# Attention and mixture of experts on 8 cores: another order of head, tail and experts, relus and the choice in PSUM, eight idle products

## The chip, the cores and the metric

One Trainium2 chip, 8 cores. Every core runs the same program on its own slice of the input. The metric is the device time of the slowest core in microseconds; lower is better. Engines are named as in the profile: PE (TensorE), DVE (VectorE), ACT (ScalarE), POOL (GpSimd) and SP (SyncE, which here only issues transfers).

## The reference, cut to what matters

The input x is 8 x 1024 x 128. One layer of masked attention with 4 heads, and then a mixture of 8 experts of which each row uses 2:

```python
def gnn(x):                                   # x is layernorm(x) of the layer's input
    q, k, v = x @ Wq.T + bq, x @ Wk.T + bk, x @ Wv.T + bv      # 4 heads of 32
    scores = clip(q @ k.T / sqrt(32), -10, 10)                 # 1024 x 1024 a head
    scores = where(adj == 0, -10, scores)
    attn = softmax(scores over each chunk of 128 keys)         # 8 chunks, each its own sum
    out = (attn @ v, summed over the chunks) @ Wo.T + bo + x
    return layernorm(out) * gamma + beta

def ffn(x):
    logits = x @ Wg + bg + bias
    vals, idx = top_k(logits, 2)
    combine = one_hot(idx) weighted by softmax(vals)           # rows x 8
    h = relu(x @ W1[e] + b1[e])                                # 8 experts, 256 wide
    return sum over e of combine[:, e] * (h @ W2[e] + b2[e])

x = x + gnn(layernorm(x)); x = x + ffn(layernorm(x))
```

## The kernel before, in words

Each core takes one of the 8 batch entries. All work is written out by hand, engine by engine, with semaphores between them; each engine's queue runs in the order of the code, and no planner reorders anything. The precision of fp32 is kept by splitting an operand into an upper part (of type fp32r) and a lower part, the rest, and adding products of the parts.

**Head.** SP loads x, adjacency parts `adj(0)` to `adj(3)` and W1. DVE normalises x, PE turns it (`turn_x`) and projects Q and K of the first 512 rows. ACT writes the upper part (`upper_part`, L671), DVE the lower (`lower_part`, L835). `turn_heads` spreads the heads into four stacks, copied by ACT and DVE (`copy_stack`). The second half of K and of Q takes another way: SP writes the parts to DRAM and reads them back as `stack_k` and `stack_q` (`stack_end`, L260 and L265). An adjacency part becomes a bound by one DVE operation (`make_bound`, L855); there are 8, each for two score steps. Before the first product PE runs `WARM_UP` idle products of the identity.

**Attention** is a loop of 16 score steps (two halves of 512 queries times 8 chunks of keys). In a step PE makes scores of two pairs of heads (`scores`, L476), DVE clips each pair against the bound (`clip`, L867), ACT takes the exponential (L688). Two steps later PE makes the sums (`sums`, L486) and the context (`context`, L496); ACT makes the reciprocal by a logarithm and an exponential (`ln_sums` L695, `one_over_sums` L701); three steps later DVE multiplies (`normalise`, L882) and POOL adds (`add_context`, L339). Between its additions POOL splits the pieces of W2 (`weight_parts`, L344 and L346), as SP brings them (`load_w2`); W1 was split before. The end of the first half of the rows (out projection, residual, norms, `turn_x2`, `gates`) runs inside steps 11 to 17.

**Choice.** `choose(c, i)` is a chain of small DVE steps for half c: logits, pairwise comparison with ties, rank, the two that are kept, their softmax. ACT makes the one exponential in it (`exp_difference`). PE turns the result (`turn_comb`, L528); ACT copies it. The weights of experts 0 and 1 are spread over the partitions by PE (`spread_weight`, L602, into a PSUM bank), those of experts 2 to 7 by a transfer through DRAM (`spread_weights`, L293 and L298).

**Experts.** There are 16, n = 0 to 15: 8 experts times 2 halves of rows. For each, `up(n)` is six PE products (L587) into the two banks `sc[n % 2]`, ACT takes the relu (L765), DVE multiplies it by the spread weight (`weighted`, L1059), ACT writes the upper part of the product (`upper_hidden`, L773), POOL (L421) the lower; its second 128 hidden units are DVE's (L1067) from n = 7 on. `down(n)` is six PE products (L623, L626) into one bank that gathers all experts of a half. The loop over n issues `up(n+1)` and then `down(n-2)`; what else belongs to the second half of the rows (`turn_x2(1)`, `gates(1)`, `choose(1, ...)`, `turn_comb(1)`) is put into it at fixed n.

Before, the relu goes to a tile in SBUF, so that `up(n)` waits only for relu(n-2). The tiles of the choice all lie in SBUF.

## Time and profile before

| | us |
|---|---|
| median of 3 runs (lowest, highest) | 155.8 (154.32, 157.1) |
| profiled execution | 155.98 |
| its span, slowest core (core 2) | 154.2 |
| spans of the 8 cores | 149.2 to 154.2 |
| busy on core 2: PE | 131.3 (85%) |
| busy on core 2: DVE | 125.5 (81%) |
| busy on core 2: ACT | 102.9 (67%) |
| busy on core 2: POOL | 85.8 (56%) |

The time of the execution is longer than the span since it takes in what lies around the first and the last instruction. A busy share is an average over the stages named above. In the timelines a line merges instructions of one kind that follow each other: its first number is the start of the first, the second the time to the end of the last, xN their count. Brackets hold the idle time of the engine ahead of it and what ended it. Numbers of lines refer to the kernel before.

### The profile page before, as it was taken

How to read it: one execution, taken by the hardware profiler on the slowest of the kernel's cores; microseconds unless marked ns; L12 is line 12 of the kernel's file. 1: busy time of each engine (PE TensorE's matmuls, PEld its weight loads, DVE VectorE, ACT ScalarE, POOL GpSimd, SP SyncE). 2: the span in 40 equal slices, each digit the busy share in tenths (PEclk: the TensorE clock that was granted, in tenths of full speed). 3: DMA queues.
4: the chain of work that ended last, by engine and by line, in shares of the span. 5: the costliest groups of instructions: out<-in, count | busy, mean ns of one | idle time of the engine just before them, and what ended most of it. 6: DMA issues, size and time to landing. Idle time of an engine off the chain costs nothing.

```text
span 154.2 us, 2131 instructions; the slowest of 8 cores (149.2 to 154.2 us)
## 1 busy us (share of the span) xinstructions
PE 131.3 (85%) x670; PEld 74.6 (48%) x670; DVE 125.5 (81%) x218; ACT 102.9 (67%) x166; POOL 85.8 (56%) x79
## 2 busy tenths in 40 slices
PE   5976899929999997996599969898978889999951
PEld 5954664222342332532112646465765557878640
DVE  1388899729599999999995582999999977999960
ACT  3125589944598896886488545779747699687711
POOL 7200999401775398935734242668996576636730
PEclk9999999975899999999959999999999999999985
DMA  4999313895999100000000000870000008600001
GB/s 89 225 288 333 141 60 134 187 245 201 215 210 348 47 0 0 2 0 0 4 0 0 0 2 9 166 242 0 0 2 0 0 25 206 254 0 0 2 0 68
DMA packets 6555, 14.29 MB, mean 93 GB/s; under 512 B 752, under 2 KB 1408, under 8 KB 6416
## 3 DMA queue, kind: packets, MB, share of 16 engines
q1 hardware_dynamic: 6256, 13.68, 30.9%
q10 hardware_dynamic: 288, 0.48, 1.9%
q8 instruction: 5, 0.08, 0.2%
q14 instruction: 6, 0.05, 0.1%
HBM read 12.55 MB, written 1.61 MB: 92 GB/s over the span
## 4 chain that ended last, share of the span: by engine, by line
PE 34%; DVE 23%; DMA 14%; issue 14%; POOL 7%; ACT 5%; SPq 2%; ACTq 0%; DVEq 0%; POOLq 0%
DVE clipped L867 7%; DMA adj<-in_adj 7%; PE scores L587 6%; POOL hid_lo L421 6%; PE pden L486 5%; DMA stack_k<-qk_parts 5%; PE pctx L496 5%; PE scores L476 4%; PE pden L623 3%; DVE weighted L1059 3%; DVE st L894 2%; DMA qk_parts<-k_hi 2%; PE pden L626 2%; DVE part_ctx L882 2%; ACT rden L701 1%
## 5 line engine op out<-in xcount | busy, mean ns | idle before, releaser
L421 POOL TENSOR_TENSOR hid_lo<-weighted,hid_hi 128x512 fp32r<-128x512 f32 x23 | 34.4, 1509 | 18.4 <-ACT hid_hi L773 18.4
L688 ACT ACTIVATE probs<-clipped 128x1024 f32<-128x1024 f32 x32 | 33.6, 1053 | 15.5 <-DVE clipped L867 15.4
L867 DVE SCALAR_TENSOR_TENSOR clipped<-scores,adj 128x1024 f32<-128x1024 f32 x32 | 37.7, 1213 | 6.3 <-PE scores L476 5.4
L339 POOL TENSOR_TENSOR ctxs<-ctxs,part_ctx 128x512 f32<-128x512 f32 x14 | 19.7, 1408 | 25.5 <-DVE part_ctx L882 25.3
L476 PE MATMUL scores<-stack_q,stack_k 128*128 128x512 f32 x64 | 22.5, 455 | 8.3 <-DVE clipped L867 4.6
L1059 DVE TENSOR_TENSOR weighted<-relu,spread 128x512 f32<-128x512 f32 x24 | 26.4, 1145 | 0.8 <-DMA spread<-comb_rows_dram 0.8
L773 ACT ACTIVATE hid_hi<-weighted 128x512 fp32r<-128x512 f32 x32 | 19.1, 632 | 6.8 <-DVE weighted L1059 6.6
L476 PEld LDWEIGHTS scores<-stack_q,stack_k 128*128 128x128 f32 x64 | 11.0, 201 | 24.3 <-DVE clipped L867 15.8
L765 ACT ACTIVATE relu<-scores,consts 128x512 f32<-128x512 f32 x32 | 20.2, 684 | 2.8 <-PE scores L587 2.8
L486 PE MATMUL pden<-probs,ones 128*32 128x512 f32 x128 | 18.8, 661 | 0.3 <-ACT lnden L695 0.3
L496 PE MATMUL pctx<-probs,v 128*32 128x512 f32 x128 | 18.4, 650 | 0.0
L587 PE MATMUL scores<-x_hi,w_hi 128*128 128x512 f32 x32 | 13.1, 409 | 0.0
L587 PE MATMUL scores<-x_lo,w_hi 128*128 128x512 f32 x32 | 12.7, 396 | 0.0
L587 PE MATMUL scores<-x_hi,w_lo 128*128 128x512 f32 x32 | 12.6, 395 | 0.0
L346 POOL TENSOR_TENSOR w_lo<-w_raw,w_hi 128x512 fp32r<-128x512 f32 x8 | 10.6, 1330 | 0.7
L882 DVE TENSOR_TENSOR part_ctx<-pctx,rden 128x512 f32<-128x512 f32 x14 | 9.5, 682 | 1.1 <-issue 1.1
L701 ACT ACTIVATE rden<-lnden 128x512 f32<-128x512 f32 x16 | 9.9, 620 | 0.1
L496 PEld LDWEIGHTS pctx<-probs,v 128*32 128x32 f32 x128 | 4.3, 118 | 11.3 <-issue 10.1
L695 ACT ACTIVATE lnden<-pden 128x512 f32<-128x512 f32 x16 | 9.3, 583 | 0.5 <-PE pden L486 0.5
L626 PE MATMUL pctx<-hid_lo,w_hi 128*128 128x512 f32 x16 | 6.7, 439 | 2.5 <-POOL hid_lo L421 2.5
L534 PE MATMUL misc<-ident 128*128 128x128 f32 x44 | 7.2, 340 | 1.6 <-POOL ident L367 1.6
L1067 DVE TENSOR_TENSOR hid_lo<-weighted,hid_hi 128x512 fp32r<-128x512 f32 x9 | 7.8, 875 | 0.2 <-ACT hid_hi L773 0.2
(160 smaller groups left out, 202.9 us busy)
## 6 DMA issues: line engine op xcount, KB each, us to landing
adj<-in_adj SPq DMA_DIRECT2D x8, 512.0 KB, 10.7
spread<-comb_rows_dram SPq DMA_DIRECT2D x12, 256.0 KB, 6.0
w_raw<-in_w SPq DMA_DIRECT2D x1, 1024.0 KB, 13.9
stack_k<-qk_parts SPq DMA_DIRECT2D x4, 256.0 KB, 4.6
w_raw<-in_w SPq DMA_DIRECT2D x4, 256.0 KB, 9.5
stack_q<-qk_parts SPq DMA_DIRECT2D x4, 256.0 KB, 4.7
xall<-in_x SPq DMA_DIRECT2D x2, 256.0 KB, 6.0
out_dram<-lnden SPq DMA_DIRECT2D x4, 128.0 KB, 3.4
```

Of the source, the lines that this page charges most:

```text
L339: pool.tensor_tensor(ctxs[qc][:, :], ctxs[qc][:, :], part_ctx[g % 2][:, :], ALU.add).then_inc(s_add, 1)
L421: pool.tensor_tensor(hid[n % HIDS][1][:, k, :], act_m[n % HIDS][:, k, :], hid[n % HIDS][0][:, k, :].bitcast(F32), ALU.subtract).then_inc(( ...
L476: q = pe.matmul(sc[pair][:, i, :], stack[1][:, h, P * k:P * (k + 1)], stack[0][:, h, QC * qc:QC * (qc + 1)], start=True, stop=True)
L486: q = pe.matmul(pden[DH * h:DH * (h + 1), :], ones[:, :], probs[g % 3][:, h, :], start=True, stop=True)
L496: q = pe.matmul(pctx[g % 2][DH * h:DH * (h + 1), :], v[:, k, DH * h:DH * (h + 1)], probs[g % 3][:, h, :], start=True, stop=True)
L587: q = pe.matmul(sc[n % 2][:, k, :], w[:, e, cols], x[:, :], start=(at == 0), stop=(at == 2))
L688: act.activation(probs[g % 3][:, heads, :], clipped[g % 2][:, heads, :], ACT.Exp, scale=CLIP / HALF)\
L765: act.activation(act_r[n % 2][:, k, :], sc[n % 2][:, k, :], ACT.Relu, bias=b1[:, e * HC + k:e * HC + k + 1]).then_inc(s_relu, 1)
L773: act.activation(hid[n % HIDS][0][:, k, :], act_m[n % HIDS][:, k, :], ACT.Copy).then_inc(s_hh, 1)
L867: dve.scalar_tensor_tensor(out=clipped[g % 2][:, heads, :], in0=sc[pair][:, :, :], scalar=-HALF, in1=bound[:, qc, k, :].unsqueeze(1).to_br ...
L882: dve.tensor_tensor(out[:, :], pctx[g % 2][:, :], rden[g % 2][:, :], ALU.mult).then_inc(s_pc, 1)
L1059: dve.tensor_tensor(act_m[n % HIDS][:, k, :], act_r[n % 2][:, k, :], weight, ALU.mult)\
```

## The change

- Head: three idle products less. On DVE the lower parts of Q and K come ahead of the bounds; only bound 0 is made in the head, and the others at steps 0, 1, 2, 5, 7, 9 and 10 (before: bounds 0 and 1 in the head, the others at 2, 4, 6, 7, 9 and 10). `scores(0, 0)` is issued ahead of `turn_heads(1, 1)`, and the projection of K's second half ahead of `scores(0, 1)`, into the bank `pctx[0]`.
- SP: it waits until all four `stack_k` loads have landed before it issues `adj(4)`; `w2(2)` and `w2(3)` are loaded ahead of `adj(6)` and `adj(7)`.
- Attention: four idle products after the context of steps 13 and 14.
- Tail: `turn_x2(0)` and `copy_x2(0)` one step earlier; `sums(15)` and `context(15)` after `up(0)`; the second half of `up(2)` after the spread weights.
- Choice: its large tiles lie in the PSUM bank `misc`. Instructions of DVE that have one operand there read the logits from a copy in it, so there is one step more (13).
- Experts: for all but experts 0 and 1 of a half the relu is written over the scores in their bank. `up(n)` then waits, half by half, for `weighted(n-2)`. Residual, norms, x2, gates, choice and comb of the second half of rows are at other n.

The diff, with less of its context:

```diff
--- before.py
+++ after.py
@@ -46,20 +46,22 @@
 ...
 STACK_LOADS = 4
-WARM_UP = 22
+WARM_UP = 19
+KEEP_WARM, KEEP_WARM_AT = 4, (13, 14)
 TOP_K = 2
 ...
 TINY = 1e-37
-BEFORE_EXP, AFTER_EXP, TOP_STEPS = 5, 6, 12
+BEFORE_EXP, TOP_STEPS = 6, 13
 ...
 SPLIT_W2 = (5, 6, 11, 14)
-BOUND_AT = (2, 4, 6, 7, 9, 10)
+RELU_IN_PSUM = (*range(2, E), *range(E + 2, NQ * E))
+BOUND_AT = (0, 1, 2, 5, 7, 9, 10)
 LAG_PV, LAG_LN, LAG_INV, LAG_NORM = 2, 2, 2, 3
@@ -120,9 +122,6 @@
 ...
         logit = sb("logit", [P, TC, E])
-
-        before = x2[:, 0:TC // 2, :].rearrange("p n (a e f) -> p (n a) e f", e=E, f=E)
-        rank = sb("rank", [P, TC, E])
         chosen = sb("chosen", [P, TC, E])
@@ -156,6 +155,9 @@
 ...
         misc = ctx.enter_context(nc.psum_tensor("misc", [P, QC], F32))
+
+        logit_bank, rank, kept = (misc[:, TC * E * n:TC * E * (n + 1)].rearrange("p (n e) -> p n e", n=TC) for n in (1, 2, 3))
+        before = misc[:, TC * E * 4:TC * E * (4 + E)].rearrange("p (n e f) -> p n e f", e=E, f=E)
@@ -228,6 +230,10 @@
 ...
+        def relu_of(n, k):
+
+            return (sc if n in RELU_IN_PSUM else act_r)[n % 2][:, k, :]
+
         def wait_lower(engine, n, k):
@@ -275,14 +281,16 @@
 ...
             stack_end(1, 3, s_stk)
+            sp.wait_ge(s_stk, STACK_LOADS * 16)
             load_adj(4)
 ...
             stack_end(0, 4, s_stq)
-            for i in range(5, ADJ_LOADS):
-                load_adj(i)
+            load_adj(5)
             load_w2(2)
             load_w2(3)
+            for i in range(6, ADJ_LOADS):
+                load_adj(i)
             sp.dma_start(b2_raw[:, :], t["b2"]).then_inc(s_b2, 16)
@@ -422,7 +430,7 @@
 ...
             for n in range(NQ * E):
-                if n == 3:
+                if n == 5:
                     lower_x2()
@@ -528,10 +536,13 @@
 ...
+            def keep_warm(count):
+
+                for i in range(count):
+                    pe.matmul(misc[:, 0:P], ident[:, :], ident[:, :], start=True, stop=True)
+
             pe.wait_ge(s_ident, 1)
-            for i in range(WARM_UP):
-
-                pe.matmul(misc[:, 0:P], ident[:, :], ident[:, :], start=True, stop=True)
+            keep_warm(WARM_UP)
             turn_x(0)
@@ -545,47 +556,55 @@
 ...
             turn_heads(0, 1)
+            scores(0, 0)
             pe.wait_ge(s_Te, 2)
 ...
             turn_heads(1, 1)
-            for i in range(G + LAG_PV):
+            project(1, 1, pctx[0])
+            scores(0, 1)
+            for i in range(1, G + LAG_PV):
                 if i < G:
 ...
                     scores(i, 1)
-                if i == 0:
-                    project(1, 1, misc)
                 if i == 1:
                     project_v(0, pctx[1])
+                    pe.wait_ge(s_lo, 3)
                     project_v(1, pctx[0])
 ...
                     project(0, 1, misc)
-                if i >= LAG_PV:
+                if LAG_PV <= i <= G:
                     sums(i - LAG_PV)
 ...
                     out_project(0)
-                if i == 16:
+                if i in KEEP_WARM_AT:
+                    pe.wait_ge(s_res, 1)
+                    keep_warm(KEEP_WARM)
+                if i == 15:
                     turn_x2(0)
 ...
-            def up(n):
+            def up(n, halves=range(HC)):
                 c, e = divmod(n, E)
 ...
                         pe.wait_ge(s_c, 2 * G)
-                if n >= 2:
+                if n >= 2 and n - 2 not in RELU_IN_PSUM:
                     pe.wait_ge(s_relu, HC * (n - 1))
 ...
                 w_hi, w_lo = w_parts[0]
-                for k in range(HC):
+                for k in halves:
+                    if n - 2 in RELU_IN_PSUM:
+                        pe.wait_ge(s_m, HC * (n - 2) + k + 1)
                     cols = slice(P * k, P * (k + 1))
 ...
                         q = pe.matmul(sc[n % 2][:, k, :], w[:, e, cols], x[:, :], start=(at == 0), stop=(at == 2))
-                q.then_inc(s_up, 1)
+                if k == HC - 1:
+                    q.then_inc(s_up, 1)
@@ -628,27 +647,32 @@
 ...
             up(0)
+            sums(G - 1)
+            context(G - 1)
             up(1)
             turn_comb(0)
-            up(2)
+            up(2, (0,))
             for e in range(SPREAD_PE):
                 spread_weight(0, e)
+            up(2, (1,))
             out_project(1)
 ...
                     up(n + 1)
-                if n == 4:
-                    turn_x2(1)
-                if E <= n < E + SPREAD_PE:
-                    spread_weight(1, n - E)
+                if n == 6:
+                    gates(1)
+                if n == E:
+                    turn_comb(1)
+                if n == E + 1:
+                    spread_weight(1, 1)
                 if n >= 2:
                     down(n - 2)
-                if n == 4:
-                    gates(1)
-                if n == E - 1:
-                    turn_comb(1)
+                if n == 5:
+                    turn_x2(1)
+                if n == E:
+                    spread_weight(1, 0)
@@ -733,27 +757,28 @@
 ...
             copy_stack(1, 2)
+            upper_part(1, 1, pctx[0], 3)
             for i in range(G + LAG_INV):
 ...
                     exp(i, 0)
-                if i == 0:
-                    upper_part(1, 1, misc, 3)
                 if i == 1:
 ...
                     ln_sums(i - LAG_LN)
+                if i == 15:
+                    one_over_sums(i - LAG_INV)
                 if i < G:
 ...
                     upper_part(0, 1, misc, 6)
-                if i >= LAG_INV:
+                if i == 15:
+                    copy_x2(0)
+                elif i >= LAG_INV:
                     one_over_sums(i - LAG_INV)
-                if i == 16:
-                    copy_x2(0)
             exp_difference(0)
@@ -762,7 +787,7 @@
 ...
                 for k in range(HC):
-                    act.activation(act_r[n % 2][:, k, :], sc[n % 2][:, k, :], ACT.Relu,
+                    act.activation(relu_of(n, k), sc[n % 2][:, k, :], ACT.Relu,
                                    bias=b1[:, e * HC + k:e * HC + k + 1]).then_inc(s_relu, 1)
@@ -789,20 +814,20 @@
 ...
                     copy_y(0)
-                if n == 4:
+                if n == 6:
                     copy_x2(1)
+                if n == E:
+                    copy_comb(1)
                 upper_hidden(n - 1)
-                if n == E - 1:
-                    copy_comb(1)
                 if n == 1:
 ...
                     relu(n + 1)
-                if n == 2:
+                if n == 3:
                     rstd_of(mv3[:, :, :], rstd3[:, :], s_mv3, 2, s_eps3, s_r3)
+                if n == 7:
+                    exp_difference(1)
                 if n == 5:
-                    exp_difference(1)
-                if n == E - 2:
                     copy_x1()
@@ -940,41 +965,41 @@
 ...
-                steps_before = (0, 1, 1, 2, 3, 4, 6, 7, 8, 9, 10, 11)[i]
+                steps_before = (0, 0, 2, 2, 3, 4, 5, 7, 8, 9, 10, 11, 12)[i]
                 if c + i > 0:
 ...
                 pairs = [P, TC, E, E]
-                mine, other = logit[:, :, :].unsqueeze(3).to_broadcast(pairs), logit[:, :, :].unsqueeze(2).to_broadcast(pairs)
-                if i == 0:
+                if i < 2:
                     dve.wait_ge(s_g, c + 1)
                     dve.wait_ge(s_gb, 1)
-                    q = dve.tensor_tensor(logit[:, :, :], misc[:, 0:TC * E].rearrange("p (n e) -> p n e", n=TC),
+                    q = dve.tensor_tensor((logit[:, :, :], logit_bank)[i], misc[:, 0:TC * E].rearrange("p (n e) -> p n e", n=TC),
                                           gate_bias[:, :].unsqueeze(1).to_broadcast([P, TC, E]), ALU.add)
-                elif i == 1:
-                    q = dve.tensor_tensor(before, other, mine, ALU.subtract)
                 elif i == 2:
+                    q = dve.tensor_tensor(before, logit_bank.unsqueeze(2).to_broadcast(pairs),
+                                          logit[:, :, :].unsqueeze(3).to_broadcast(pairs), ALU.subtract)
+                elif i == 3:
                     q = dve.tensor_reduce(top[:, 0, :], logit[:, :, :], axis=AX.X, op=ALU.max)
-                elif i == 3:
+                elif i == 4:
                     dve.wait_ge(s_ties, 2)
                     q = dve.tensor_tensor(before, before, ties[:, :, :].unsqueeze(1).to_broadcast(pairs), ALU.is_gt)
-                elif i == 4:
-                    q = dve.tensor_tensor(chosen[:, :, :], logit[:, :, :], per_expert(top[:, 0, :]), ALU.subtract)
                 elif i == 5:
-                    q = dve.tensor_reduce(rank[:, :, :], before, axis=AX.X, op=ALU.add)
+                    q = dve.tensor_tensor(chosen[:, :, :], logit_bank, per_expert(top[:, 0, :]), ALU.subtract)
                 elif i == 6:
+                    q = dve.tensor_reduce(rank, before, axis=AX.X, op=ALU.add)
+                elif i == 7:
                     dve.wait_ge(s_d2, c + 1)
-                    q = dve.scalar_tensor_tensor(out=chosen[:, :, :], in0=rank[:, :, :], scalar=float(TOP_K),
-                                                 in1=chosen[:, :, :], op0=ALU.is_lt, op1=ALU.mult)
-                elif i == 7:
-                    q = dve.tensor_reduce(top[:, 1, :], chosen[:, :, :], axis=AX.X, op=ALU.add)
+                    q = dve.scalar_tensor_tensor(out=kept, in0=rank, scalar=float(TOP_K), in1=chosen[:, :, :],
+                                                 op0=ALU.is_lt, op1=ALU.mult)
                 elif i == 8:
+                    q = dve.tensor_reduce(top[:, 1, :], kept, axis=AX.X, op=ALU.add)
+                elif i == 9:
                     q = dve.reciprocal(top[:, 1, :], top[:, 1, :])
-                elif i == 9:
+                elif i == 10:
                     dve.wait_ge(s_zero, 1)
 ...
                         dve.wait_ge(s_cTT, 1)
-                    q = dve.tensor_tensor(comb, chosen[:, :, :], per_expert(top[:, 1, :]), ALU.mult)
-                elif i == 10:
+                    q = dve.tensor_tensor(comb, kept, per_expert(top[:, 1, :]), ALU.mult)
+                elif i == 11:
                     q = dve.tensor_scalar(comb2[:, :, 0:E].bitcast(F32R), comb, 1.0, None, ALU.mult)
@@ -1000,20 +1025,20 @@
 ...
             norm1(1)
+            dve.wait_ge(s_consts, 16)
+            lower_part(0, 0, pctx[0], 1)
             make_bound(0)
-            make_bound(1)
-            dve.wait_ge(s_consts, 16)
+            lower_part(1, 0, sc[1][:, 0, :], 2)
+            copy_stack(0, 1)
+            copy_stack(1, 1)
             dve.wait_ge(s_rows, 16)
-            lower_part(0, 0, pctx[0], 1)
-            lower_part(1, 0, sc[1][:, 0, :], 2)
             output_bias()
-            for h in (1, 3):
-                for which in range(2):
-                    copy_stack(which, h)
+            copy_stack(0, 3)
+            copy_stack(1, 3)
             for i in range(G):
                 clip(i, 0)
-                if i == 1:
-                    lower_part(1, 1, misc, 3)
+                if i == 0:
+                    lower_part(1, 1, pctx[0], 3)
                 if i == 3:
@@ -1022,7 +1047,7 @@
 ...
                 if i in BOUND_AT:
-                    make_bound(2 + BOUND_AT.index(i))
+                    make_bound(1 + BOUND_AT.index(i))
                 if i == 12:
@@ -1056,7 +1081,7 @@
 ...
                 dve.wait_ge(s_relu, HC * n + k + 1)
-                dve.tensor_tensor(act_m[n % HIDS][:, k, :], act_r[n % 2][:, k, :], weight, ALU.mult)\
+                dve.tensor_tensor(act_m[n % HIDS][:, k, :], relu_of(n, k), weight, ALU.mult)\
                     .then_inc(s_m, 1)
@@ -1067,7 +1092,6 @@
 ...
-            residual(1)
             for n in range(NQ * E + 1):
@@ -1075,17 +1099,19 @@
 ...
                 if n == 0:
+                    residual(1)
                     stats2(1)
 ...
                     centre(1)
+                if n == 2:
                     norm2()
                     stats3(1)
-                if n == 2:
+                if n == 3:
                     norm3(1)
-                if n == 4:
+                if n == 6:
                     for step in range(BEFORE_EXP):
                         choose(1, step)
-                if n == 5:
+                if n == 7:
                     for step in range(BEFORE_EXP, TOP_STEPS):
```

## Rows read from the trace of the kernel before

**Rows 1.** Core spans and mean granted clock of each core.

```profile
core 2: 154.2 us, clock 0.951
...
core 7: 149.2 us, clock 0.987
```

**Rows 2.** Page, slices: granted clock in tenths, one digit a slice.

```profile
PEclk9999999975899999999959999999999999999985
```

**Rows 3.** Chain of waits of core 2: start us, us, what.

```profile
13.84 0.76 DVE q_lo L835
...
21.70 3.33 DMA qk_parts<-k_hi
...
26.37 7.24 DMA stack_k<-qk_parts
```

**Rows 4.** Timeline of core 2, head: start us, us, what, xcount [idle <-releaser].

```profile
8.97 0.66 PE L437 MATMUL misc<-ident,xn 128*128 128x128 f32 x4 [0.16 <-DVE xn L827]
...
11.55 0.69 ACT L671 ACTIVATE q_hi<-pctx,consts 128x512 fp32r<-128x512 f32 x1 [0.87 <-PE pctx L441]
...
18.80 3.52 DVE L867 SCALAR_TENSOR_TENSOR clipped<-scores,adj 128x1024 f32<-128x1024 f32 x3
```

**Rows 5.** Timeline of core 4, attention.

```profile
36.21 1.74 SPq L265 DMA_DIRECT2D stack_q<-qk_parts  x4
...
46.90 0.69 DVE L855 TENSOR_SCALAR adj<-adj 128x1024 f32<-128x1024 int32 x1 [1.00 <-DMA adj<-in_adj]
...
50.90 0.63 POOL L344 TENSOR_SCALAR w_hi<-w_raw 128x512 fp32r<-128x512 f32 x1 [6.72 <-DMA w_raw<-in_w]
...
54.29 0.69 DVE L882 TENSOR_TENSOR part_ctx<-pctx,rden 128x512 f32<-128x512 f32 x1 [1.57 <-POOL ctxs L339]
```

**Rows 6.** Timeline of core 2, clips of score steps 8 and 12.

```profile
50.65 2.34 DVE L867 SCALAR_TENSOR_TENSOR clipped<-scores,adj 128x1024 f32<-128x1024 f32 x2
...
64.76 2.36 DVE L867 SCALAR_TENSOR_TENSOR clipped<-scores,adj 128x1024 f32<-128x1024 f32 x2 [0.27 <-PE scores L476]
```

**Rows 7.** Waits of core 2: us in total, times, longest us.

```profile
PE scores L476 <- DVE clipped L867: 4.6, 8, 1.2
```

**Rows 8.** Timeline of core 2, end of attention and choice.

```profile
77.53 1.94 PE L486 MATMUL pden<-probs,ones 128*32 128x512 f32 x8
...
87.07 0.19 DVE L951 TENSOR_TENSOR logit<-misc,gate_bias 128x32 f32<-128x32 f32 x1 [0.67 <-PE misc L522]
...
89.24 1.05 DVE L966 SCALAR_TENSOR_TENSOR chosen<-rank,chosen 128x32 f32<-128x32 f32 x1
...
91.45 0.62 PE L528 MATMUL misc<-ident,comb 128*40 128x128 f32 x4 [1.52 <-DVE comb L980]
```

**Rows 9.** Users of the tile weighted, xcount: ns min/median/max, first and last start.

```profile
L1059 DVE TENSOR_TENSOR weighted<-relu,spread x24: 676/730/1785, 103.0 to 144.9; 128x512 f32<-128x512 f32 x24
...
L1059 DVE TENSOR_TENSOR weighted<-relu,pctx x6: 652/680/689, 95.9 to 124.4; 128x512 f32<-128x512 f32 x6
...
L421 POOL TENSOR_TENSOR hid_lo<-weighted,hid_hi x23: 1267/1468/1840, 97.3 to 146.1; 128x512 fp32r<-128x512 f32 x23
...
L773 ACT ACTIVATE hid_hi<-weighted x32: 626/630/647, 96.6 to 146.7; 128x512 fp32r<-128x512 f32 x32
```

**Rows 10.** Page, groups: busy us, mean ns of one | idle before, releaser.

```profile
L765 ACT ACTIVATE relu<-scores,consts 128x512 f32<-128x512 f32 x32 | 20.2, 684 | 2.8 <-PE scores L587 2.8
```

**Rows 11.** Chain of waits of core 2, experts.

```profile
135.43 1.40 PE scores L587 x6
...
138.23 1.40 PE scores L587 x6
```

**Rows 12.** Timeline of core 2, second comb and end.

```profile
119.93 0.62 PE L528 MATMUL misc<-ident,comb 128*40 128x128 f32 x4
...
148.39 0.50 PE L626 MATMUL pden<-hid_lo,w_hi 128*128 128x512 f32 x1 [1.73 <-DVE hid_lo L1067]
...
151.12 0.66 ACT L779 ACTIVATE lnden<-pden 128x256 f32<-128x256 f32 x2 [3.79 <-PE pden L626]
```

## The prediction

> **What bounds the kernel now.** I read the cores first. The time is that of the slowest core; core 2 spans 154.2 us at a granted clock of 0.951, core 7 149.2 us [rows 1]. So up to 5 us of the time is disturbance that other cores don't have. The slices of the granted clock show core 2 down to half level (1.2 instead of 2.4 GHz) in two places, each after TensorE had waited: slices 9 to 11, around 31 to 42 us, and slice 21, around 79 us [rows 2]. Then the chain of waits and the timelines, in three stages.
>
> Attention's first half hangs on transfers. On core 2 the second half of K goes to DRAM at 21.70 and is back as stack only at 26.37 + 7.24 = 33.61 [rows 3], about 3 us after the engines could have used it. On core 4 stack_q is asked for at 36.21, DVE waits 1.00 for an adjacency part until 46.90, and POOL waits 6.72 for a piece of w2, so that normalise, two steps on, waits 1.57 for POOL's addition [rows 5]. From score step 8 on the steps are DVE's own: 50.65 to 64.76 is 14.1 us for four steps on core 2 [rows 6].
>
> The choice of experts is a chain of small DVE steps, 87.07 to 91.45, in which one step on 32 elements takes 1.05 because it stands behind POOL [rows 8].
>
> In the experts TensorE is the bound only for a while: the six products of `up` take 1.40 and follow each other at 138.23 - 135.43 = 2.80, so `down` is the other 1.40 [rows 11]. Before and after, it waits. In the last experts DVE's multiply of relu (SBUF) by spread weight (SBUF) takes 0.676 to 1.785, with the weight in PSUM 0.652 to 0.689 [rows 9]; a pair of the former is up to 2.46 beside POOL, and the last `down` waits 1.73 for a lower half and then runs cold [rows 12].
>
> **The sum**, against the profiled execution: 155.98 us, of which 154.2 is the span and 1.8 lies around it. It is 0.2 above the median of the runs (155.8), which I carry as no difference.
>
> *Head.* q_hi is ready at 11.55 + 0.69 = 12.24, but q_lo starts at 13.84, behind two bound steps and the rows [rows 3, 4]. Now it can start at 12.3, and K's lower part comes after one bound step, near 13.8. But the last turned heads now stand behind scores(0,0), which wait for four stack copies; stepping through 0.23 a product (1.40 / 6) I get the first clip at 18.4 instead of 18.80: 0.4 gained. The three idle products less at the start cost nothing: the first turn of x waits for DVE's xn at 8.97 [rows 4]; without that cover they would be a gain. The fp32 projection of K's second half moves ahead of scores(0,1), so k_hi is ready near 19.3 instead of 21.70. That delays the second clip by 0.4, hidden by DVE's own queue.
>
> *SP's queue.* K's write starts 2.4 us earlier, and SP now waits for all four stack_k loads before it issues adj(4) and w2(0), w2(1). I expect stack_k by 29: the stall and the cold stretch of core 2 go. What is late next: adj(4), w2 and then the q parts queue behind this wait. The q parts (1.5 MB with adj and w2 ahead) land near 36.8, like core 4's 36.2; adj(5) came 46.90 - 36.21 = 10.7 after that [rows 5], so about 47.5, and bound 5 holds DVE until step 8 at 48.2. Four steps at 14.0 put step 12 at 62.2 instead of 64.76 [rows 6]: **2.5 gained** on core 2. On core 4 w2(2), w2(3) now come before adj(6) and adj(7), about 2 us earlier, which covers its wait of 1.57. Two adjacency loads are late by a w2 piece each; their bounds are due at steps 9 and 10, after 51, so I cost this at nothing. DVE's total of bound steps is the same, only earlier. The ends for this term: nothing (adj(5) lands at 50), and 4.9 (stall 3.1 plus what follows cold).
>
> *Idle products.* Four fp32 products in steps 13 and 14 stand where TensorE waits for DVE's clip, up to 1.2 us a time [rows 7]; about 1.2 us each time, then. Free, and the exponentials set what follows: without the cold stretch, where eight products take 1.94 [rows 8], context(13) ends before it is asked for. Bounds: 0.3 lost to 1.7 gained; I take nothing beyond what is in the next term.
>
> *Tail and choice.* turn_x2(0) goes ahead of sums(14), copy_x2(0) ahead of the last logarithms: gates come some 1.9 earlier. The choice adds one step (0.2) and loses the wait for POOL (1.05 to 0.2), as its operands lie in PSUM. But exp_difference(0) stands behind ln_sums(15) on ScalarE, and sums(15) now comes after up(0): the exponential is late by 1.5. turn_comb(0) at 90.5 instead of 91.45 [rows 8]: 0.95 gained.
> What the PSUM operand itself costs: the row with the weight in PSUM is 0.652 at least, the one with both in SBUF 0.676 [rows 9], so nothing. The Trainium skill (VectorE: DVE Perf Modes, section on the TRN2 errata) has a fixed 120 cycles for a PSUM source against 58 for SBUF; by that, an estimate, eleven steps of the choice would be 0.7 us longer and the time 147.9.
>
> *First experts, up to turn_comb(1) at 119.93* [rows 12]. From turn_comb(0) that is 28.5 us. TensorE has seven `up` and six `down` (18.2) and some 28 small products in it (about 4.3, an estimate at two thirds of 0.23 each, as most have a quarter of the columns), so 6.0 of waiting. The multiplies of six experts give DVE back up to 6 x 1.1. I book 2.0 only, for three things are late next: POOL makes both lower halves, 2 x 1.468 = 2.94 an expert [rows 9]; `up(n)` now waits for weighted(n-2), as the relu sits in its bank, so centring, norm and choice on DVE hold TensorE (a wait that the old kernel did not have, worst at up(4) and up(5)); and the multiply of expert 2 has its spread weight by DMA only near 99.3. With up(9) now ahead of it, turn_comb(1) is at 119.93 - 0.95 - 2.0 + 1.4 = 118.4. Bounds: 2.0 more (POOL at 2.6 an expert), or 2.0 less.
>
> *After turn_comb(1).* Ten `down`, six `up` are 22.4; small products 2.6; gaps 1.2. ScalarE copies comb(1) before the upper halves, DVE's multiplies stay under 1.4 a pair; the spread weight of expert 10 lands some 8.6 after turn_comb(1), when TensorE has 9.6 of other work: cover 1.0. At the end the wait of 1.73 and the cold products go, all but 0.4, as the lower half may still stand behind POOL. So 118.4 + 26.2 = 144.6 instead of 151.12 [rows 12]: **6.5 gained**, the 0.95 and the 2.0 included; 1.8 is the spreading of the second comb, the rest the end.
>
> Sum: 2.5 + 6.5 = 9.0, less 0.2 that I hold back for the core that is slowest then: 155.98 - 8.8 = **147.2 us**.
>
> **Rivals.**
> *Transfers keep attention:* SP's wait delays the q parts and adj(5) to 50; attention gives 0.4. For: the 10.7 after stack_q; against: K's write starts 2.4 earlier. 149.3 us, 0.12.
> *POOL and the bank-bound relu take the experts' gain:* turn_comb(1) at 120.4 and 1.5 of lower-half wait at the end, 150.7 us, 0.14. For: 2.94 an expert. Against: with the relu in PSUM DVE takes no lock from POOL.
> *Both together:* 152.8 us, about no change, 0.10.
> *Slower:* ScalarE becomes the bound in every expert whose relu is written to PSUM. Now it has 2 x 0.684 + 2 x 0.630 = 2.6 an expert [rows 9, 10] against 2.80; the trace has no such write. It decides from 0.77 a relu; at twice the duration it is 4.0 an expert, twelve times 1.2 more: 147.2 + 14 = 161 us, 0.04. The other end is no change a write. The Trainium skill (ScalarE: Activation LUTs) calls PSUM the faster destination for ScalarE, which speaks against this rival; no row here shows it.
> *More:* every core like core 7 [rows 1] and TensorE hardly waits in the first experts: 149.2 + 1.8 - 6.5 - 1.0 = 143.5 us, 0.10.
>
> **Numbers.** Forecast 0.50, at 147.2. The range 143.0 to 152.6 takes in all but the slower case and half of "both". Faster by over 2% (below 152.7): 0.50 + 0.12 + 0.14 + 0.10, less 0.02 for the edge, 0.84; within 2%, what a measurement of this kernel can't tell from no change, 0.11; slower 0.05.
>
> **What would show it.** In the changed profile: first clip at 18.4; stack_k landed by 29 and no half-clock slices before 60; step 8 near 48 and step 12 near 62; a w2 wait on POOL under 5; turn_comb(0) at 90.5 less the 2.5; weighted at 0.65 to 0.70 for all; relu into PSUM under 0.70; the pitch of `up` still 2.80; no wait over 0.5 before the last `down`. Wrong if step 8 stays after 50, if the pitch rises above 2.9, or if TensorE waits for weighted at many `up`.

## The result, and the profile after

| | before | changed |
|---|---|---|
| median, us (range, runs) | 155.25 (154.32 to 157.10, 4) | 146.59 (145.32 to 147.91, 4) |
| ratio, with 95% interval | 1 | 0.943 (0.930 to 0.957) |
| profiled execution, us (slowest span) | 155.98 (154.2) | 145.32 (143.5) |
| busy PE / DVE / ACT / POOL, us | see above | 127.2 / 114.1 / 101.7 / 81.1 |

Measured a second time beside other kernels, the changed kernel had 146.22 us (145.2 to 147.78, 6 runs), ratio 0.935 (0.926 to 0.943). Medians are over all executions; ratios, here and below, leave out those in which the cores of one die ran longer at a lower granted clock, and those over 1.5% above the fastest of their kernel. All rows of the changed kernel below are of its profiled execution, and of core 0, its slowest, unless another is named; a bare "changed" is that kernel.

The cores (answers to [rows 1]):

```profile
core 0: 143.5 us, clock 0.984
core 1: 139.6 us, clock 1.000
...
core 4: 139.6 us, clock 0.995
core 5: 143.0 us, clock 1.000
```

The granted clock in slices of 3.6 us (answers to [rows 2]):

```profile
PEclk9999999999999959999999999999999999999998
```

In the kernel before, core 2 was cold (TensorE's clock at its half level) around 31 to 42 us and at 79. Here one slice at half level is left, 50 to 54 us, and four of the eight cores end 2 to 4 us after the others: mainly by one cause, shown next. The timeline of core 0 (start us, us, what, xcount, idle before and its releaser) up to the first clip of step 12 answers to [rows 3 to 6]:

```profile
18.45 1.21 DVE L892 SCALAR_TENSOR_TENSOR clipped<-scores,adj 128x1024 f32<-128x1024 f32 x1
...
18.70 0.69 ACT L695 ACTIVATE k_hi<-pctx,consts 128x512 fp32r<-128x512 f32 x1 [0.49 <-PE pctx L449]
...
21.48 1.75 SPq L271 DMA_DIRECT2D stack_k<-qk_parts  x4
29.45 0.35 SPq L260 DMA_DIRECT2D adj<-in_adj  x1
...
47.46 0.69 DVE L880 TENSOR_SCALAR adj<-adj 128x1024 f32<-128x1024 int32 x1 [2.02 <-DMA adj<-in_adj]
48.07 2.35 DVE L892 SCALAR_TENSOR_TENSOR clipped<-scores,adj 128x1024 f32<-128x1024 f32 x2
...
49.34 0.73 PE L484 MATMUL scores<-stack_q,stack_k 128*128 128x512 f32 x2 [1.74 <-DVE clipped L892]
...
51.62 1.94 PE L494 MATMUL pden<-probs,ones 128*32 128x512 f32 x8
...
62.10 2.36 DVE L892 SCALAR_TENSOR_TENSOR clipped<-scores,adj 128x1024 f32<-128x1024 f32 x2 [0.44 <-PE scores L484]
```

The upper part of K's second half is ready at 18.70 + 0.69 = 19.39 and goes to DRAM at once. SyncE issues adj(4) only at 29.45, when the last stack_k has landed, and what stands behind it in the queue starts later: DVE waits 2.02 us for adj(5), TensorE 1.74 for DVE, and soon after a group of eight products (51.62) takes 1.94 us instead of the 1.07 that such a group takes at the full clock. Step 8 is at 48.1, 47.0, 47.4 and 46.3 us on cores 0, 3, 5 and 6, and at 44.6 to 45.3 on the four others, where adj(5) was there in time.

The end of attention and the first choice, same timeline (answers to [rows 8]):

```profile
81.37 1.75 DVE L960 TENSOR_TENSOR x_lo<-x2s,x_hi 128x512 fp32r<-128x512 f32 x1 [0.97 <-ACT x_hi L734]
83.05 0.18 DVE L975 TENSOR_TENSOR logit<-misc,gate_bias 128x32 f32<-128x32 f32 x1
...
85.44 0.60 ACT L719 ACTIVATE lnden<-pden 128x512 f32<-128x512 f32 x1 [3.02 <-PE pden L494]
...
86.60 0.21 ACT L738 ACTIVATE chosen<-chosen 128x32 f32<-128x32 f32 x1
...
86.92 0.20 DVE L991 SCALAR_TENSOR_TENSOR misc<-misc,chosen 128x32 f32<-128x32 f32 x1 [1.62 <-ACT chosen L738]
...
88.28 0.62 PE L536 MATMUL misc<-ident,comb 128*40 128x128 f32 x4 [0.46 <-DVE comb L1005]
```

The choice's steps in PSUM take 0.18 to 0.43 us each, and then DVE waits 1.62 us for one exponential on ScalarE that stands behind the last logarithm and the reciprocal made from it.

The experts: users of the tile weighted (count, ns least/median/most, first and last start; answers to [rows 9]), then the group of the relu in PSUM on the page ([rows 10]), then the chain of waits at the end ([rows 11]):

```profile
L1084 DVE TENSOR_TENSOR weighted<-scores,spread x24: 660/678/692, 96.3 to 136.0; 128x512 f32<-128x512 f32 x24
L429 POOL TENSOR_TENSOR hid_lo<-weighted,hid_hi x23: 1268/1292/1727, 92.0 to 137.6; 128x512 fp32r<-128x512 f32 x23
L1092 DVE TENSOR_TENSOR hid_lo<-weighted,hid_hi x9: 748/1358/1769, 118.5 to 138.1; 128x512 fp32r<-128x512 f32 x9
```

```profile
L790 ACT ACTIVATE scores<-scores,consts 128x512 f32<-128x512 f32 x24 | 14.9, 662 | 3.4 <-PE scores L605 3.4
```

```profile
127.63 1.36 PE scores L605 x6
...
130.35 1.36 PE scores L605 x6
```

No multiply is over 0.692 us, where up to 1.785 stood before, and GpSimd's lower half has come down from 1468 to 1292 ns. From one `up` to the next it is 130.35 - 127.63 = 2.72 us, six products of 1.36 and `down` of as much. The ends of the last stages (answers to [rows 12]):

```profile
114.84 0.62 PE L536 MATMUL misc<-ident,comb 128*40 128x128 f32 x4 [0.17 <-DVE comb L1005]
...
140.45 0.66 ACT L804 ACTIVATE lnden<-pden 128x256 f32<-128x256 f32 x2 [2.63 <-PE pden L645]
```

So, from the slowest core of the one profile to that of the other, the 10.67 us between the two last copies (151.12 against 140.45) are: up to step 12's clip 64.76 - 62.10 = 2.66; from there to turn_comb(0) 26.69 - 26.18 = 0.51; from turn_comb(0) to turn_comb(1) 28.48 - 26.56 = 1.92, although one more `up` stands in it; from turn_comb(1) to the last copy 31.19 - 25.61 = 5.58.

This pairs core 2 with core 0, and core 2 is not typical of the kernel before. Steps 8 to 12 took 14.1 us on it, but 16.3 to 17.3 on cores 1, 3, 4 and 5, where GpSimd waited 4.6 to 7.0 for a piece of w2 and DVE's normalise then 0.5 to 1.6 for GpSimd; in the changed kernel they take 13.0 to 14.0 on all eight. And from step 12 to turn_comb(0) the kernel before took 26.7 us on cores 2, 3, 6 and 7, but 28.0 to 28.3 on cores 0, 1, 4 and 5, where TensorE's clock fell after a wait for ScalarE; in the changed kernel it is 26.2 on all eight. Core 1 of the kernel before, a row of its timeline and then a window (us; then PE, PEld, DVE, ACT, POOL busy with their counts, the granted clock, the DMA share, GB/s):

```profile
80.53 1.07 PE L486 MATMUL pden<-probs,ones 128*32 128x512 f32 x8 [1.98 <-ACT lnden L695]
...
80.00:86.00 6.00, 5.45 (x32) 1.58 (x36) 2.67 (x4) 4.24 (x8) 2.55 (x2) 0.72 0.00 0
```

Cores 3 and 6 had the same wait of 1.98 and kept the full clock (1.00 in that window), so the fall is not certain after it. By the stages of those four cores the tail's edits gained 1.9 to 2.1 us and not 0.51.

### The profile page after: what moved, and what is told of

Read it like the earlier page. It is cut to its first block, busy times and chain, and to the rows that moved or that the text cites. A ratio compares the mean times of both kernels' runs of the same rounds, so it can differ in the third digit from the quotient of the medians.

```text
span 143.5 us, 2156 instructions; the slowest of 8 cores (139.6 to 143.5 us)
## 1 busy us (share of the span) xinstructions
PE 127.2 (89%) x680; PEld 74.7 (52%) x680; DVE 114.1 (79%) x220; ACT 101.7 (71%) x166; POOL 81.1 (56%) x79
## 4 chain that ended last, share of the span: by engine, by line
PE 39%; DVE 22%; DMA 14%; POOL 9%; issue 7%; ACT 5%; SPq 1%; ACTq 0%; DVEq 0%; POOLq 0%
PE scores L605 12%; DVE clipped L892 7%; DMA adj<-in_adj 6%; PE pden L642 5%; DMA qk_parts<-q_hi 4%; POOL w_lo L354 4%; DMA xall<-in_x 4%; PE pctx L642 3%; PE pden L645 3%; PE pden L494 3%; PE scores L484 2%; DVE st L919 2%; DVE weighted L1084 2%; POOL w_hi L352 2%; POOL xn L395 2%
## 5 line engine op out<-in xcount | busy, mean ns | idle before, releaser
L429 POOL TENSOR_TENSOR hid_lo<-weighted,hid_hi 128x512 fp32r<-128x512 f32 x23 | 29.6, 1310 | 16.9 <-ACT hid_hi L798 16.8
L347 POOL TENSOR_TENSOR ctxs<-ctxs,part_ctx 128x512 f32<-128x512 f32 x14 | 19.3, 1381 | 20.2 <-DVE part_ctx L907 20.0
L484 PE MATMUL scores<-stack_q,stack_k 128*128 128x512 f32 x64 | 21.7, 440 | 5.7 <-DVE clipped L892 5.6
L798 ACT ACTIVATE hid_hi<-weighted 128x512 fp32r<-128x512 f32 x32 | 18.4, 636 | 0.0
L494 PE MATMUL pden<-probs,ones 128*32 128x512 f32 x128 | 17.9, 633 | 0.0
L790 ACT ACTIVATE scores<-scores,consts 128x512 f32<-128x512 f32 x24 | 14.9, 662 | 3.4 <-PE scores L605 3.4
L504 PE MATMUL pctx<-probs,v 128*32 128x512 f32 x128 | 16.8, 595 | 0.0
L1084 DVE TENSOR_TENSOR weighted<-scores,spread 128x512 f32<-128x512 f32 x24 | 15.2, 678 | 1.6 <-ACT scores L790 1.6
L1092 DVE TENSOR_TENSOR hid_lo<-weighted,hid_hi 128x512 fp32r<-128x512 f32 x9 | 11.4, 1273 | 0.9 <-ACT hid_hi L798 0.9
L542 PE MATMUL misc<-ident 128*128 128x128 f32 x54 | 8.7, 331 | 1.6 <-POOL ident L375 1.6
L542 PEld LDWEIGHTS misc<-ident 128*128 128x128 f32 x54 | 8.2, 241 | 3.3 <-issue 1.7
```

Of the source, the lines that this page charges most:

```text
L347: pool.tensor_tensor(ctxs[qc][:, :], ctxs[qc][:, :], part_ctx[g % 2][:, :], ALU.add).then_inc(s_add, 1)
L429: pool.tensor_tensor(hid[n % HIDS][1][:, k, :], act_m[n % HIDS][:, k, :], hid[n % HIDS][0][:, k, :].bitcast(F32), ALU.subtract).then_inc(( ...
L484: q = pe.matmul(sc[pair][:, i, :], stack[1][:, h, P * k:P * (k + 1)], stack[0][:, h, QC * qc:QC * (qc + 1)], start=True, stop=True)
L494: q = pe.matmul(pden[DH * h:DH * (h + 1), :], ones[:, :], probs[g % 3][:, h, :], start=True, stop=True)
L504: q = pe.matmul(pctx[g % 2][DH * h:DH * (h + 1), :], v[:, k, DH * h:DH * (h + 1)], probs[g % 3][:, h, :], start=True, stop=True)
L542: pe.matmul(misc[:, 0:P], ident[:, :], ident[:, :], start=True, stop=True)
```

## The experiments

The main theory is that the relus in PSUM and the new order between the experts (the places of what belongs to the second half of the rows) carry most of the gain and pay only together: the bank spares DVE the wait for GpSimd, but binds `up(n)` to weighted(n-2). Its rival is that each edit is worth something by itself, and the sum is the whole. For attention, the theory is that the head's order gives the gain and SyncE's wait costs some of it; the rival, that the wait gives it. Each kernel below was timed in 5 rounds beside the kernel before, whose medians were 156.04 to 156.72 us; ratios are to it.

**Relus back in SBUF** (all else changed).

```diff
-RELU_IN_PSUM = (*range(2, E), *range(E + 2, NQ * E))
+RELU_IN_PSUM = ()
```

> The changed kernel with every relu written to its tile in SBUF again, nothing else undone. My theory (DVE's multiply with one operand in PSUM no longer waits for POOL): the multiplies by a spread weight spread again from 0.68 to about 1.8 us, the pitch of up goes from 2.72 to about 2.9, a wait of 1 us or more stands ahead of the last down, and the time is 3 to 5 us above the changed kernel's 146.6, so 149.5 to 151.5. Rival (the order of tail and experts made the gain, the place of the relu little): at most 1 us more, 146.6 to 147.6, with the pitch at 2.72 to 2.80. A third: up no longer waits for weighted, so the first experts run better and the time falls below 146.6.

Measured: 153.67 us, ratio 0.985 (0.979 to 0.990). Users of the tile weighted on core 6, the slowest:

```profile
L1084 DVE TENSOR_TENSOR weighted<-relu,spread x24: 658/1461/1800, 97.0 to 144.2; 128x512 f32<-128x512 f32 x24
L429 POOL TENSOR_TENSOR hid_lo<-weighted,hid_hi x23: 1275/1553/1744, 91.9 to 145.1; 128x512 fp32r<-128x512 f32 x23
```

Beside the new order the relus' place is worth some 7 us, more than any of the theories said. In the changed order most multiplies with both operands in SBUF fall beside GpSimd's halves: the median is 1461 ns, against 730 in the kernel before [rows 9], so for these multiplies the new order is worse placed than the old one. DVE's busy time is 124.4 instead of 114.1, and from turn_comb(0) to turn_comb(1) it is 30.6 to 31.1 us on the eight cores, against 26.5 to 27.4 in the changed kernel.

**The kernel before, with only the relus in PSUM.** `relu_of` and the wait of `up(n)` for weighted(n-2), as in the change; every order as before.

> The kernel before, with its own order, and only the relus of all but experts 0 and 1 of a half written over their scores (and up waiting for weighted, half by half). Theory A (DVE's lock is the lever, whatever the order): the pitch of up falls from 2.80 to 2.72, the wait ahead of the last down goes, multiplies at 0.68; 4 to 6 us less than before, 150 to 152. Theory B (it pays only with the new order, since up now waits for weighted behind norms and choice): 0 to 2 us less, 154 to 156, with more waits of TensorE for weighted than the 3.7 us of the changed kernel.

Measured: 159.38 us, ratio 1.021 (1.016 to 1.026): slower, and neither theory had it. Timeline of TensorE on core 2, the slowest, only where it waited for DVE's multiplies at an `up`:

```profile
105.75 0.50 PE L594 MATMUL scores<-x_hi,w_hi 128*128 128x512 f32 x1 [3.35 <-DVE weighted L1067]
...
119.55 0.50 PE L594 MATMUL scores<-x_hi,w_hi 128*128 128x512 f32 x1 [1.57 <-DVE weighted L1067]
```

From turn_comb(0) to turn_comb(1) it is 32.0 to 33.5 us, against 28.48 before, though here too the multiplies have 678 ns. The old kernel never had these two waits: with its relus in SBUF `up(n)` needed only ScalarE. After turn_comb(1) the banks do pay in the old order too: 27.3 us to the last copy on every core, against 29.0 to 31.2.

**The changed kernel with the old order between the experts.** Residual, norms and choice of the second half (DVE), their square roots, exponential and copies (ScalarE), turns and gates (TensorE) and lower_x2 (GpSimd) go back to their old experts; on DVE:

```diff
+            residual(1)
             for n in range(NQ * E + 1):
 ...
                 if n == 0:
-                    residual(1)
                     stats2(1)
                 if n == 1:
                     centre(1)
-                if n == 2:
                     norm2()
                     stats3(1)
-                if n == 3:
+                if n == 2:
                     norm3(1)
-                if n == 6:
+                if n == 4:
                     for step in range(BEFORE_EXP):
                         choose(1, step)
-                if n == 7:
+                if n == 5:
```

> The changed kernel with the old places of residual, norms, choice, turns and gates of the second half between the experts (VectorE, ScalarE, TensorE and GpSimd's lower_x2); head, end of attention, queue and the relus and the choice in PSUM stay as changed. Theory A, the relus in PSUM pay only where nothing on VectorE that waits for GpSimd stands between two weighted hiddens: from the first turn of the comb to the second 31 to 34 us instead of 26.6, TensorE's clock falls in it, total 151 to 154. Theory B, the order between the experts is worth little and the head was what the earlier combination lacked: 27 to 28.5 us for that stretch, total 147 to 149.

Measured: 152.50 us, ratio 0.975 (0.966 to 0.985), beside 146.22 of the changed kernel in the same session: the first theory, 6.3 us. From turn_comb(0) to turn_comb(1) it is 30.9 to 32.3 us on the eight cores. Timeline of core 6, DVE and TensorE:

```profile
97.73 1.14 DVE L940 SCALAR_TENSOR_TENSOR pden<-pden,rstd,xall 128x128 f32<-128x128 f32 x4
98.90 0.89 DVE L917 BATCH_NORM_STATS2 st<-pden 128x6 f32<-128x128 f32 x4
99.83 0.38 DVE L921 BATCH_NORM_AGGREGATE mv<-st 128x2 f32<-128x6 f32 x4
100.12 1.25 DVE L1082 TENSOR_TENSOR weighted<-scores,spread 128x512 f32<-128x512 f32 x2
```

```profile
100.83 0.79 PE L605 MATMUL scores<-x_hi,w_hi 128*128 128x512 f32 x1 [3.34 <-DVE weighted L1082]
```

Norm and statistics stand ahead of the multiply; the moment its first half is done (100.12 + 0.63), the `up` starts, 3.34 us late. What that costs beyond itself is in the busy times of the windows (us; then PE, PEld, DVE, ACT, POOL busy with their counts, the granted clock, the DMA share, GB/s), first of this kernel's core 6, then of the changed kernel's core 0, which both had turn_comb(0) at 88.3 to 88.5:

```profile
98.00:104.00 6.00, 3.17 (x8) 2.49 (x9) 5.78 (x20) 3.31 (x8) 4.76 (x4) 0.66 0.16 61
104.00:112.00 8.00, 8.00 (x36) 6.47 (x35) 2.44 (x8) 4.58 (x9) 2.36 (x3) 0.82 0.00 1
```

```profile
98.00:104.00 6.00, 5.47 (x24) 4.14 (x24) 5.93 (x20) 5.47 (x13) 6.00 (x5) 1.00 0.21 81
104.00:112.00 8.00, 8.00 (x42) 6.56 (x41) 4.86 (x13) 6.65 (x14) 6.51 (x6) 1.00 0.00 1
```

After the wait TensorE runs at the half level of its clock (its products follow each other by 0.43 us up to 106 us, not 0.23), and from 98 to 112 us it does 44 products instead of 66. The change spreads the same steps over more experts, so that none holds a multiply long. Of the 6.3 us nearly all lies between the turns: 30.9 to 32.3 there without up(9), against 26.5 to 27.4 with it.

**The choice in SBUF** (12 steps as before, all else changed).

> The changed kernel with the choice in SBUF tiles again and its 12 steps of before. My theory: the step on 32 elements behind POOL costs about 0.85 again in the first choice and one step of 0.2 is saved; the second choice waits for POOL several times, which now holds up(n) through weighted: 1.0 to 2.5 us more than 146.6. Rival (the exponential behind ln_sums(15) sets the end of the choice whatever its steps take): within 0.5 of 146.6.

Measured: 147.78 us, ratio 0.947 (0.943 to 0.952), 1.2 to 1.6 above the changed kernel's two medians. The first choice loses next to nothing: from the last clip to turn_comb(0) it is 10.32 to 10.33 us, against 10.28 to 10.32 in the changed kernel. The second loses 1.5 to 4.2 between the turns (28.1 to 30.7 us, against 26.56 on the changed kernel's core 0), as GpSimd is then at lower halves without a break (5.4 us for four, from 110.99). Timeline of DVE on core 1, the slowest, three steps of it:

```profile
111.11 1.46 DVE L979 TENSOR_TENSOR x<-logit 128x256 f32<-128x256 f32 x1
...
112.61 1.40 DVE L984 TENSOR_TENSOR x<-x,ties 128x256 f32<-128x256 f32 x1
113.93 1.28 DVE L986 TENSOR_TENSOR chosen<-logit,top 128x32 f32<-128x32 f32 x1
```

In the changed kernel the same three are 0.43, 0.43 and 0.18 us: 3.1 us of DVE's time.

**The exponential and the comb early.** exp_difference(0) ahead of ln_sums(15) on ScalarE, and turn_comb(0) ahead of up(1) on TensorE:

```diff
+            turn_comb(0)
             up(1)
-            turn_comb(0)
```

> The changed kernel with the exponential of the logits' differences put ahead of the last logarithm of the sums on ScalarE, and the first turn of the comb put ahead of up(1) on TensorE. Theory A, in the changed kernel the choice's last steps wait for that exponential, which stands behind the last sums (wait 1.62 us): the first turn of the comb starts 1 to 1.6 us earlier after the last clip (8.7 to 9.3 instead of 10.28), total 145.2 to 146. Theory B, from there on TensorE's own work sets the end, and what the comb gains is lost at out_project(1) or at the spread weights: the same total, 146.2 to 147.

Measured: 146.27 us beside 146.22: the second theory. Timeline of core 7, the slowest:

```profile
86.54 0.20 DVE L991 SCALAR_TENSOR_TENSOR misc<-misc,chosen 128x32 f32<-128x32 f32 x1
...
87.90 0.62 PE L536 MATMUL misc<-ident,comb 128*40 128x128 f32 x4 [0.46 <-DVE comb L1005]
88.27 0.48 PE L605 MATMUL scores<-x_hi,w_hi 128*128 128x512 f32 x1
```

DVE's wait of 1.62 is gone and the comb is turned 8.7 us after the last step's clip (79.21) instead of 10.28. But from there to turn_comb(1) it takes 27.9 instead of 26.56, as up(1) now lies inside: 36.6 in all instead of 36.8. The choice only seemed to set the end of this stage: while it ran, TensorE had up(1) to do, which now comes behind it.

**No idle products** in steps 13 and 14 (`KEEP_WARM_AT = ()`; the 19 at the start stay).

> The changed kernel without the eight idle products in steps 13 and 14. My theory: on some cores TensorE drops to half clock around 75 to 80 us, but the exponentials set what follows, so 0 to 0.7 us more than 146.6. Rival 1: the cold stretch reaches the choice and it is 1 to 2 us more. Rival 2: the idle products cost what they take, 2 x 1.16 us busy, and the time falls by 0.5 or more.

Measured: 146.32 us, ratio 0.938 (0.933 to 0.943), no difference. The windows of core 0 without them (columns as above), and those of the changed kernel:

```profile
68.00:74.00 6.00, 4.37 (x28) 1.23 (x24) 5.97 (x15) 3.64 (x7) 3.91 (x4) 0.85 0.00 0
74.00:80.00 6.00, 5.51 (x38) 2.04 (x30) 5.03 (x9) 5.27 (x8) 2.55 (x2) 0.86 0.00 0
```

```profile
68.00:74.00 6.00, 5.27 (x34) 2.41 (x32) 6.00 (x9) 3.95 (x5) 3.71 (x4) 1.00 0.00 0
74.00:80.00 6.00, 4.43 (x34) 1.46 (x38) 5.97 (x18) 5.37 (x10) 1.77 (x3) 1.00 0.00 0
```

The products keep the clock at its full level: from 68 to 80 us it is 1.00 on all eight cores with them, and 0.86 on four and 1.00 on four without. That is worth nothing because DVE is the bound there (5.97 of 6 us busy without them, 6.00 with them, in the first window), and from step 12 to turn_comb(0) it is 26.2 us on every core of both. So these products are not what removed the loss in that stage on four cores of the kernel before.

**Head and bounds in the old order** (all else changed, SyncE's new queue and the 19 idle products too).

> The changed kernel with the head of before: bounds 0 and 1 ahead of the lower parts, the others at steps 2, 4, 6, 7, 9, 10, and the projection of K's second half after scores(0, 1). SP's queue stays new. My theory: K's second half goes out near 21.4 instead of 19.4, stack_k lands near 31, the q parts and adj(5) up to 2 us later through SP's wait, step 8 near 50 on the slow cores; 1 to 2 us more than the changed kernel. Rival (the head is hidden by the wait for adj(5)): within 0.5 us.

Measured: 149.51 us, ratio 0.956 (0.952 to 0.960), 3 more than the changed kernel and more than expected. Timeline of SyncE's queue on core 5, and its waits (us in total, times, longest):

```profile
22.96 0.33 SPq L266 DMA_DIRECT2D qk_parts<-k_hi  x1
...
33.14 0.35 SPq L260 DMA_DIRECT2D adj<-in_adj  x1
...
40.75 1.74 SPq L271 DMA_DIRECT2D stack_q<-qk_parts  x4
```

```profile
PE scores L484 <- DMA stack_q<-qk_parts: 3.9, 1, 3.9
DVE adj L879 <- DMA adj<-in_adj: 3.9, 1, 3.9
```

K's write is 22.96 - 19.42 = 3.5 us later than in the changed kernel's core 0. Of this 2 us are the order: the write comes 2.9 us after the core's own first clip, against 0.97; the rest is that core 5 had its first clip late (20.06, against 18.45). Through SyncE's wait adj(4) is 3.7 later, then the parts of q, then adj(5): step 8 lies at up to 51.3 us. The experiment undoes the head's order as a whole; that the write of K is what counts in it is read from this chain of transfers.

**SyncE's old queue** (no wait for stack_k, adj(5) to adj(7) ahead of w2(2) and w2(3)).

> The changed kernel with SP's old queue: no wait for the stack_k loads, and w2(2), w2(3) after adj(6), adj(7). My theory: POOL waits 6 us or more for w2 again and normalise waits behind it on the cores whose adjacency is late, stack_k lands near 29 to 30 in spite of the company, as it starts early; 1 to 2 us more than 146.6. Rival (SP's wait itself delays the q parts and adj(5), so that attention is held by it): adj(5) lands before 46 and the time is 1 to 2 us less.

Measured: 145.85 us, ratio 0.931 (0.926 to 0.936): 0.4 to 0.7 below the changed kernel's medians, where 1 to 2 us more or less had been expected. **SyncE without the wait alone:**

```diff
             stack_end(1, 3, s_stk)
-            sp.wait_ge(s_stk, STACK_LOADS * 16)
             load_adj(4)
```

> The changed kernel without SP's wait for the stack_k loads; w2(2), w2(3) stay ahead of adj(6), adj(7). Theory A (the wait holds adj(5), the order of w2 helps POOL): no wait for adj(5) at step 7 or one under 0.5, step 8 before 46.5 on every core, POOL's wait for w2 under 5; 1 to 1.5 us less than the changed kernel, near 145.3. Theory B (transfers only change places, both are the same bytes): within 0.5 us of it, with the wait at stack_k or stack_q instead.

Measured: 145.25 us, ratio 0.926 (0.921 to 0.931). Step 8 is at 44.9 to 47.5 us, and DVE waits for no adjacency part on any core. By the medians the wait that the change adds costs 1.0 to 1.3 us; the intervals of the ratios overlap (0.926 to 0.943 with it), but the latest core has step 12 at 60.5 instead of 62.1 and 62.0 in the two profiles with the wait. **Bound 5 at step 8 instead of 7** (`BOUND_AT = (0, 1, 2, 5, 8, 9, 10)`):

> The changed kernel with bound 5 made after the clips of step 8 instead of step 7 (it is needed at step 10). Theory A (DVE stands 2.0 us at step 7 for an adjacency part it does not need yet): the wait goes and the slow cores reach step 12 up to 2 us earlier; 1 to 2 us less than the changed kernel. Theory B: the wait moves to stack_q or to step 8, less than 0.5 us of gain.

Measured: 146.43 us, ratio 0.932 (0.926 to 0.938), not to be told from the changed kernel. Step 8 is at 47.0 us at the latest instead of 48.1, and steps 8 to 12 then take 14.3 to 15.1 us instead of 13.0 to 14.0.

**The changed kernel again**, and with it **three edits together**: no wait of SyncE's, bound 5 at step 8, exponential and comb early.

> The changed kernel itself, beside the other three, so that the differences between them and it come from the same chip. Both theories: 146 to 147.5 us, ratio to the kernel before 0.935 to 0.95.

> The three edits that looked free of loss together: SyncE without the wait for the stack's transfer ahead of adj(4), a bound at step 8 instead of 7, and the exponential and the comb early. If they add up: 1.3 of the wait, up to 0.3 of the bound and 0.5 to 1.4 of the comb, 143.5 to 144.8 us. If the comb's gain is lost again on TensorE: 145 to 145.5.

Measured: 146.22 (ratio 0.935) and 144.71 us (143.83 to 146.78), ratio 0.927 (0.919 to 0.936). 1.5 us less, at the upper end of the first expectation; the intervals of the ratios overlap. But the three did not simply add up. The comb comes 1.6 earlier (24.6 from step 12 instead of 26.2) and loses it again up to turn_comb(1), which takes 27.8 to 28.1 on seven cores instead of 26.5 to 27.4, as when the exponential and the comb alone were early; what is left comes from the queue and the bound, by which the latest core has step 12 at 60.1. The spans are 140.1 to 142.0 us, so the cores no longer fall into two groups.

Undone one at a time in the changed kernel, the relus (7), the order between the experts (6.3), the head (3) and the choice (1.4) come to about 18 us, where the whole change is worth 9 to 10: the rival that they add up is out. How much the relus and the order are worth to each other is shown from both sides: without either the changed kernel is at 0.985 and 0.975, with both at 0.935, and the relus alone make the kernel before slower. The new head and tail with neither of them was not run, nor the new order alone in the kernel before, so whether either alone would be worth something there is not shown.

## Why the prediction was right, and where it was not

It said 147.2 us within 143.0 to 152.6; measured were 146.59 and 146.22. The direction and most of the mechanisms were right. One step missed in its role (SyncE's wait), and two terms in their size (the tail and the first experts).

*Head: held.* First clip 18.45 (18.4 forecast), K's second half ready 19.39 (19.3).

*SyncE's queue: size held, role missed.* The stack landed near 29.4 (29), step 8 at 48.07 (48.2), step 12 at 62.10 (62.2): the 2.5 us came, 2.66. But I let the gain hang on SyncE's wait too. It comes from the new head, by its traces from K's earlier write: with the old head and the new wait the gain is gone (149.51, step 12 at up to 66.3), with the new head and no wait it is all there and by the medians 1 larger (145.25). "No half-clock slices before 60" was wrong on the slowest core: I had the wait for adj(5) in the sum, and not that TensorE would idle 1.74 behind it and go cold as it had before. GpSimd's wait for w2 was 4.9 (under 5), and 5.1 on core 5. The sum followed core 2 alone, whose steps 8 to 12 were said to be DVE's own; on four other cores they were not, and there the stage gained 3 to 4 us (from 16.3 to 17.3 down to 13.0 to 13.5), where I had costed the earlier loads of w2 as a cover for 1.57.

*Idle products: size held.* Nothing, shown by leaving them out. But it is DVE that sets the pace there (5.97 of 6 us busy), not the exponentials (3.6 of 6) as I had it. The products kept the clock up, but the 1.7 that I had as the upper bound of their gain was not there to be had, since DVE had no time free.

*Tail and choice: this step failed in size.* 0.95 was forecast; from core 2 to core 0 0.51 came, and on the four cores whose clock had fallen there 1.9 to 2.1, which the forecast did not look at. The gates came early as said, but DVE's x_lo, both operands in SBUF, stood beside GpSimd's addition and took 1.75 instead of 0.69, and then the exponential, which I had named as late by 1.5, held the choice for 1.62. And the comb's time was not worth what I booked: brought forward by 1.6 more, it changed the total by nothing. The tail's edits were not undone one by one, so their shares are not known. The PSUM banks' gain, which I put at the first choice (1.05 to 0.2), lies in the second, 1.2 to 1.6 us.

The operand's own price: steps with a PSUM operand and 32 elements take 0.18 to 0.20 us, with both in SBUF 0.17 to 0.19 where GpSimd is idle, so no cost, as in the sum. The Trainium skill (VectorE: DVE Perf Modes, section on the TRN2 errata) has 120 against 58 fixed cycles; here the difference is 0.01 us at most, and by its figures the time would have been 147.9.

*First experts: mis-sized, on the good side.* With up(9) counted against it, 28.48 - 26.56 = 1.92 gained, where I had 2.0 - 1.4 = 0.6. The three things that I called late next were there but small: TensorE waits 1.4 for weighted in two places, GpSimd's halves are 1.29 instead of 1.47, and for the first comb's spread weights DVE waits 0.6 to 0.7 us on cores 3, 5 and 6, where the stage takes 27.3 and not 26.6, and not at all on core 0. The rival "POOL and bank-bound relu take the gain" describes in part the change without its order between the experts: its price was said to be 3.5 us, and that kernel costs 6.3, with TensorE's clock fallen behind the wait; the late lower half at the end, which the rival had too, did not come.

*After turn_comb(1): nearly held.* 25.61 for 26.2. The last `down` waits for no more than 0.3 us (products of 0.91 instead of 0.62). Six `up` at a pitch of 2.72 instead of the 2.80 that I held to be fixed are 0.5 of the 0.6. The cover of 1.0 for the spread weights of the second comb didn't hold everywhere: DVE waits for them 2.9, 1.3 and 0.9 us on cores 3, 5 and 6, and not at all on core 0. Only core 3 pays for it, with 26.3 us after turn_comb(1) instead of 25.6. ScalarE's relu into PSUM takes 662 ns, into SBUF it took 684 [rows 10]: the slower rival is out. The Trainium skill (ScalarE: Activation LUTs, section "Step-by-step: what each stage is for") calls PSUM the faster destination, and here it is, by 22 ns.

The forecast was 1.9 us above the profiled execution (147.2 against 145.32) and 0.6 to 1.0 above the medians. The misses were 1.3 in the first experts, 0.6 after them and 0.2 in attention on the one side, 0.4 in the tail on the other, and the 0.2 held back.

Nearly all misses point the same way, so the number does not owe its nearness to errors that cancel. That core 2 could stand for all was luck in part, since half of the cores lost their time elsewhere.

What stays open: how much of the 2.1% loss of the relus alone belongs to norms and how much to the choice was not separated. Nor were the edits of the tail, and the three idle products less at the start were never put back.
